# State-space stage: its first batch prepared between the experts of the last dense batch

## The diff under test

The preparation of the first state-space batch is cut into its turns, and these are run between the experts of the last dense batch, on TensorE, ScalarE and VectorE. The set-up of the state-space weights moves ahead of the first group of the second part, and the normalising of the first batch on GpSimd ahead of all gathers. The late adds get other turns. The buffers of the expert stage are laid out in another order.

```diff
-LATE_ADDS = (6, 13, 30)
+LATE_ADDS = (20, 28, 31)
...
+        beside(4 * expert + 1)
         if expert:
             second_layer(expert - 1)
         if d == 0:
             routing(2 * expert + 1)
+        beside(4 * expert + 3)
...
-    if f.dense:
+    if f.state_space:
+        next(f.state_space.tensor)
+        dense_tensor(pe, m, f, 1, Beside(f.state_space.tensor).until)
+    elif f.dense:
         dense_tensor(pe, m, f, 1)
...
# dense_scalar, behind the activations of each expert
+        beside(4 * expert + 3)
...
# sorted_scalar
+        if f.state_space and g == f.parts[0].groups:
+            next(f.state_space.scalar)
+    if f.state_space:
+        dense_scalar(act, m, f, 1, prepared_beside())
...
# sorted_vector
     def last_dense():
         for expert in range(E):
             if expert in DENSE_ADDS:
                 add(f.parts[0], f.parts[0].sorted[DENSE_ADDS[expert]])
+                if f.state_space and expert == 0:
+                    dve.wait_ge(f.added, f.base.added + 2)
+                    for r in range(3):
+                        dve.wait_ge(f.stored[r], ...)
+                    beside = Beside(state_space)
+            if f.state_space:
+                beside.until(min(4 * expert + 5, NG - 1))
             add_expert(1, expert)
         add_biases(1)
+        if f.state_space:
+            beside.until(NG - 1)
...
     for g in range(len(f.groups)):
         more = g + 4 < len(f.groups)
+        if f.state_space and g == f.parts[0].groups:
+            next(state_space)
...
# mamba_tensor
-    body((0, 0), None, None)
     yield
+    yield from prepare((0, 0), None)
+    yield NG
     rounds(pe, body, done=1)
...
# mamba_vector
+    beside = Beside(prepare((0, 0), None))
+    for n in range(NG):
+        yield n
+        beside.until(n)
+        if n == 12:
+            steps.begin((0, 0))
+            take_statistics(dve, nc, m, s, (0, 1), stage, steps)
+        adds.until(n)
     adds.until(NG)
-    yield
+    yield NG
     rounds(dve, body, done=1)
```

More of the change, by code:

```diff
@@ L342, in front_tensor, with dense_tensor @@
     ranks(pe, m, f, 0)
-def dense_tensor(pe, m, f, d):
+def dense_tensor(pe, m, f, d, beside=lambda turn: None):
     NB, unit, part = f.blocks, f.dense[d], f.parts[d]
@@ L486, in front_scalar, with dense_scalar @@
     exponentials(act, f, 0)
-def dense_scalar(act, m, f, d):
+def dense_scalar(act, m, f, d, beside=lambda turn: None):
     NB, unit = f.blocks, f.dense[d]
@@ L519, in activate, with prepared_beside, until @@
             act.activation(f.hid[:, g % 3, n, :], m.bank[2 + g % 3][:, n * P:(n + 1) * P], f.func, bias=bias).then_inc(f.hidden, 1)
+    def prepared_beside():
+        prepared = []
+        def until(turn):
+            if not prepared:
+                act.wait_ge(f.kept, f.dense[1].kept)
+                for r in range(3):
+                    act.wait_ge(f.stored[r], f.base.stored[r] + 16 * len(range(r, len(f.chunks), 3)))
+                prepared.append(Beside(f.state_space.scalar))
+            prepared[0].until(turn)
+        return until
     if f.dense:
@@ L784, in first_dense @@
             statistics_ahead()
+    if f.state_space:
+        state_space = mamba_vector(dve, nc, m, s, f.state_space, stage + 1, lambda: Beside(late_adds()))
+        f.state_space.vector = state_space
     def last_dense():
@@ L789, in last_dense @@
                 add(f.parts[0], f.parts[0].sorted[DENSE_ADDS[expert]])
+                if f.state_space and expert == 0:
+                    dve.wait_ge(f.added, f.base.added + 2)
+                    for r in range(3):
+                        dve.wait_ge(f.stored[r], f.base.stored[r] + 16 * len(range(r, len(f.chunks), 3)))
+                    beside = Beside(state_space)
+            if f.state_space:
+                beside.until(min(4 * expert + 5, NG - 1))
             add_expert(1, expert)
         add_biases(1)
+        if f.state_space:
+            beside.until(NG - 1)
     def late_adds():
@@ L840, in sorted_vector @@
     if f.state_space:
[L841 to L846, removed]
+        dve.wait_ge(f.added, f.base.added + BATCHES)
     else:
@@ L886, in gather @@
                 pool.wait_ge(f.gathered[b % 4], f.base.gathered[b % 4] + 16 * TILES * f.top * f.gathers_before(b))
-            if f.state_space and p == 1 and b == part.sorted[0]:
-                next(f.state_space.pool)
             for v in [part.sort_lane + k * part.sort_tiles + (b - part.sorted[0]) * TILES + t for t in range(TILES) for k in range(f.top)]:
@@ L922, in sorted_pool @@
             f.state_space.pool = mamba_pool(pool, nc, m, s, f.state_space, stage + 1)
+            next(f.state_space.pool)
         for p, part in enumerate(f.parts):
@@ L1779, in mamba_scalar @@
     act.wait_ge(f.rates_ready, 1)
+    yield
     steps = Steps(act, f.scalar_steps, 2)
@@ L1846, in body, with mamba_vector @@
                 front.until(NG + n)
-    body((0, 0), None, None)
-    yield
+    yield from prepare((0, 0))
+    yield NG
     rounds(act, body, done=1)
-def mamba_vector(dve, nc, m, s, f, stage, adds):
+def mamba_vector(dve, nc, m, s, f, stage, late_adds):
     dve.wait_ge(f.rate_exps, 1)
@@ L1867, in mamba_vector @@
     dve.wait_ge(f.rates_ready, 1)
+    yield
+    adds = late_adds()
     credit(dve, f.driven, 2)
@@ L1956, in body @@
                 front.until(NG + n)
-            if not now and not former:
-                adds.until(n)
-    body((0, 0), None, None)
+    beside = Beside(prepare((0, 0), None))
[6 more added lines that the diff above has]
+        adds.until(n)
     adds.until(NG)
-    yield
+    yield NG
     rounds(dve, body, done=1)
@@ L2353, in experts_plan @@
                 f.yg = tile(f"yg{n}", [P, sum(part.sort_lanes for part in f.parts), P])
+                if f.dense:
+                    f.dense_hid = tile(f"dense_hid{n}", [P, 2, blocks, S])
+                    f.gates_turned = tile(f"gates_turned{n}", [DENSE_ROWS, DENSE_UNITS, P])
+                    tokens = tile(f"tokens{n}", [P, 3, S])
                 f.ys = tile(f"ys{n}", [P, len(f.groups) if f.back else 12, P])
@@ L2360, in experts_plan @@
                 if f.dense:
-                    f.tokens[1] = tile(f"tokens{n}", [P, 3, S])
-                    f.dense_hid = tile(f"dense_hid{n}", [P, 2, blocks, S])
-                    f.gates_turned = tile(f"gates_turned{n}", [DENSE_ROWS, DENSE_UNITS, P])
+                    f.tokens[1] = tokens
                     f.dense_gates, f.bias = dense_gates, bias
@@ L2502, in _ @@
                         do(pe)
+                if n + 1 < len(stages) and stages[n + 1] == MAMBA:
+                    mamba.tensor = mamba_tensor(pe, nc, m, s, mamba, n + 1)
                 if stages[n] == HEADS:
@@ L2508, in _ @@
                     tensor(pe, nc, m, s, f, n)
-                if n + 1 < len(stages) and stages[n + 1] == MAMBA:
-                    mamba.tensor = mamba_tensor(pe, nc, m, s, mamba, n + 1)
-                    next(mamba.tensor)
                 if n + 1 < len(stages) and stages[n + 1] == HEADS:
@@ L2526, in _ @@
                 arrived(act, stages[n], n)
+                if n + 1 < len(stages) and stages[n + 1] == MAMBA:
+                    mamba.scalar = mamba_scalar(act, nc, m, s, mamba, n + 1)
                 if stages[n] == HEADS:
@@ L2532, in _ @@
                     scalar(act, nc, m, s, f, n)
-                if n + 1 < len(stages) and stages[n + 1] == MAMBA:
-                    mamba.scalar = mamba_scalar(act, nc, m, s, mamba, n + 1)
-                    next(mamba.scalar)
                 if n + 1 < len(stages) and stages[n + 1] == HEADS:
```

## The program it belongs to

```python
def _L1_ffn_ref(x, gate, W1, b1, W2, b2):
    raw_gate = softmax(einsum('btd,de->bte', x, gate))
    topk_scores, topk_idx = top_k(raw_gate, 2)
    ...
    h = relu(einsum('btd,edh->beth', x, W1) + b1)
    expert_out = einsum('beth,ehd->betd', h, W2) + b2
    return einsum('bte,betd->btd', gate_topk, expert_out)

def _mamba(x, ...):
    xin, z = split(einsum('bld,ed->ble', x, in_proj_w), 2)
    xin = silu(causal_conv_of_4_taps(xin) + conv_b)
    dt, Bmat, Cmat = split(einsum('bld,ed->ble', xin, x_proj_w), ...)
    delta = softplus(einsum('blr,dr->bld', dt, dt_proj_w) + dt_proj_b)
    deltaA = exp(delta * A)          # A = -exp(A_log), 16 states per channel
    deltaBu = delta * Bmat * xin
    hs = scan over l of (h = deltaA * h + deltaBu)
    y = (einsum('bldn,bln->bld', hs, Cmat) + xin * D) * silu(z)
    return einsum('bld,od->blo', y, out_proj_w)
```

## The kernel as it stood

| | before |
|---|---|
| median of 3 runs | 2082.9 us |
| the profiled execution | 2083.38 us |
| its span in the profile | 2081.6 us |
| TensorE busy | 1668.5 us (80%) |
| VectorE busy | 1583.5 us (76%) |
| ScalarE busy | 1076.1 us (52%) |
| GpSimd busy | 1012.5 us (49%) |

### Profiler output for the unedited kernel

How to read it: one execution, slowest core, us unless ns; L and a number is a source line. 1 busy time by engine, 2 the same in 40 slices (tenths; PEclk the granted TensorE clock), 3 DMA queues, 4 the chain that set the end, 5 groups by cost and what they waited for, 6 DMA issues and landing times. The chain is left out here.

```text
span 2081.6 us, 28314 instructions
## 1 busy us (share of the span) xinstructions
PE 1668.5 (80%) x8632; PEld 974.5 (47%) x8632; DVE 1583.5 (76%) x3206; ACT 1076.1 (52%) x1980; POOL 1012.5 (49%) x841
## 2 busy tenths in 40 slices
PE   5535984999999996894559895888988998886897
PEld 2314971233333322893347782443444443434785
DVE  6995557888888884454887564899899899998665
ACT  4441652566666676563882553445545544532363
POOL 5643781222121114473315472567667667573756
PEclk9665996899999998797779897999998999997998
DMA  9703224233333300233001440000000000000253
GB/s 251 98 0 42 75 80 81 37 42 46 48 48 43 42 13 22 58 90 99 0 1 59 127 110 16 1 0 1 1 0 0 0 0 0 0 1 0 74 144 103
DMA packets 132624, 96.44 MB, mean 46 GB/s; under 512 B 15368, under 2 KB 124976, under 8 KB 132368
## 3 DMA queue, kind: packets, MB, share of 16 engines
q1 hardware_dynamic: 121360, 72.02, 17.7%
q0 software_dynamic: 11136, 22.86, 3.6%
HBM read 37.87 MB, written 37.24 MB: 36 GB/s over the span
## 5 line engine op out<-in xcount | busy, mean ns | idle before, releaser
L1982 POOL TENSOR_TENSOR m_hc<-m_state,bc 128x512 f32<-128x512 f32 x256 | 352.7, 1379 | 197.9 <-DVE m_state L1916 197.9
L1342 DVE TENSOR_REDUCE maxima<-banks 128x1 f32<-128x512 f32 x512 | 320.3, 682 | 35.8 <-PE banks L1179 34.6
L1295 ACT ACTIVATE h_p<-banks 128x512 f32<-128x512 f32 x512 | 274.7, 597 | 111.0 <-PE banks L1187 109.1
L1916 DVE TENSOR_TENSOR_SCAN m_state<-banks,m_drive 128x512 f32<-128x512 f32 x256 | 312.5, 1221 | 24.4 <-ACT banks L1841 22.4
L1841 ACT ACTIVATE banks<-banks,rates 128x512 f32<-128x512 f32 x256 | 168.6, 661 | 300.8 <-PE banks L1678 300.1
L1179 PE MATMUL banks<-ks,qs 128*128 128x512 bf16 x512 | 205.1, 403 | 38.1 <-DMA qs<-nothing 24.0
L519 ACT ACTIVATE hid<-banks,slot 128x128 f32<-128x128 f32 x616 | 182.3, 366 | 102.5 <-PE banks L419 102.1
L419 PE MATMUL banks<-xt,slot 128*128 128x128 f32 x1232 | 185.5, 289 | 13.2 <-issue 9.5
L1187 PE MATMUL banks<-qs,ks 128*128 128x512 bf16 x512 | 191.5, 383 | 3.1 <-DMA qs<-h_less 1.4
L1669 PE MATMUL banks<-high,choose 128*128 128x512 f32 x256 | 142.9, 558 | 50.7 <-DVE m_drive L1910 31.1
L1910 DVE TENSOR_TENSOR m_drive<-banks,bc 128x512 f32<-128x512 f32 x256 | 173.6, 678 | 7.1 <-PE banks L1670 6.6
(11 more groups left out here) (557 smaller groups left out, 3301.4 us busy)
## 6 DMA issues: line engine op xcount, KB each, us to landing
qs<-part SPq DMA_DIRECT2D x144, 64.0 KB
ks<-part SPq DMA_DIRECT2D x144, 64.0 KB
xg<-sorted_x SPq DMA_DIRECT2D x28, 256.0 KB
sorted_y<-ys SPq DMA_DIRECT2D x28, 256.0 KB, 2.7
xg<-rows SPq DMA_DIRECT2D x20, 258.0 KB
t1w<-in_t1w SPq DMA_DIRECT2D x16, 256.0 KB, 5.7
yg<-home SPq DMA_DIRECT2D x16, 256.0 KB, 4.2
sorted_x<-zeros SPq DMA_DIRECT2D x2, 1984.0 KB, 10.1
```

The costliest lines, as they stand in the source:

```text
L1295: act.activation(f.p[:, slot % 2, j, :], m.bank[5 + item % SHIFTED_BANKS][:, :], ACT.Exp, scale=1.0 / math.sqrt(HD)).then_inc(f.exps, 1)
L1342: dve.reduce_max(f.maxima[:, tile, head:head + 1], m.bank[bank][:, :], AX_X).then_inc(f.ring_read, 1)
L1916: dve.tensor_tensor_scan(f.state[:, n % 4, :], m.bank[2 + n % 2][:, :], f.drive[:, n % 4, :], 0.0, ALU.mult, ALU.add).then_inc(f.states, 1)
L1982: pool.tensor_tensor(f.hc[:, n % 8, :], f.state[:, n % 4, :], f.bc[:, now[1] % 2, 1, :], ALU.mult).then_inc(f.weighed, 1)
```

## Measured

The kernel now needs 0.61% less time.

The changed kernel takes 2068.54 us (median of 6 runs, 2064.63 to 2071.13) against 2081.61 us before (median of 6, 2076.69 to 2084.46). The ratio is 0.9939, with a 95% interval of 0.9927 to 0.9952: 12.7 us less, between 10.0 and 15.2. 2064 us was predicted, with 2054 to 2074 as the range; as a change that was 19.2 us less, from 2082.9 us.

What follows compares the result with a forecast made beforehand. The prediction took the kernel as bound by unbroken TensorE work in the last dense batch, then by the preparation's engine-to-engine chain. Its sum was 2082.9 - 21.7 (earlier first drive) + 2.5 (set-up) = 2063.7 us, predicted as 2064, range 2054 to 2074.

Steps and rivals of the forecast that it cites:

- The direction and the floor: Joined last dense batch and preparation: only idle time goes; 30.6 + 16.6 = 47.2 us of TensorE work instead of 80.1.
- The set-up's cost: State-space weights' set-up, about 3.3 us of VectorE, moved between the two parts' groups where TensorE bounds: 2.5 us charged.
- the estimate of 11 us for turns in which engines wait for each other: Joined stretch, at its start and end: 11 us added to the floor, putting the first drive near 1285 us.
- the last batch's adds: VectorE's adds just ahead of the first drive, 3.87 us before the change, counted among the waits at the stretch's end.
- The way to the other side: Dense experts' adds and activations held back behind the chain, so lengths add up, plus set-up's stall: 2086 us; slower 0.02.

Runs made afterwards that it cites:

- the four test kernels: Changed kernel with interleaving undone (2075.56 us), late adds at turns 16, 17, 20 (2063.44), ScalarE's turn 26 held behind last expert's activations (2068.48), or both latter edits (2061.69).

## Looking back

### Why the prediction was right, and what it mis-sized

**Main cause.** The joined stretch of last dense batch and preparation, up to the first drive product of the scans, fell from 80.1 to 64.8 us, by 15.3 us, because idle time went, and the set-up's new place costs 2.3 us of it again; the kernel's 12.7 us are the difference. With the preparation left whole behind the dense batch, but the set-up of the weights moved ahead, the stretch was 71.3 us: 4.7 us came from TensorE no longer waiting for that set-up, and 4.1 us from its staying at the higher clock level through the transposes, the taps and the matmuls on w_in (granted clock 1.00 instead of 0.70 in the same 17 us). The remaining 6.5 us came with running the chain between the experts, the new turns of the late adds included (VectorE's adds of gathered results to `x` for the second part's batches). These turns were a bad choice: with the late adds in a wait of VectorE instead, the stretch was 57.6 us, so that there the chain between the experts was worth 13.7 us.

**The direction and the floor were right.** The forecast was that nothing but idle time goes, and that TensorE would be packed with 30.6 us of dense work and 16.6 us of preparation, 47.2 us. TensorE's packed work ran from 1228.90 to 1275.64 us, 46.7 us, in which the last expert's second layer and the biases are missing, 3.1 us at the higher clock level. Of the 46.7 us, 1.0 us were waits and 1.8 us were lost to a stretch at the lower level (1262 to 1265 us, granted clock 0.50), so that the work itself is 47.0 us at the higher level. The forecast took the matmuls at that pace, which is nearly right, but it didn't see that this pace and the earlier set-up need no interleaving: they gave 8.8 us of the stretch's 15.3 us without it.

**The set-up's cost was right.** 2.5 us were charged for the set-up between the groups of the two parts. VectorE's 31 results of the second part took 32.65 us before and 34.94 us after, 2.3 us more (from the start of the result ahead of them to the start of the last); in the four test kernels it was 34.66 to 35.12 us.

**The step that failed is the estimate of 11 us for turns in which engines wait for each other.** It measured 17.6 us (64.8 less 47.2), 6.6 us more, which is nearly all of what is missing between the 19.2 us forecast and the 12.7 us gained; the time still fell within the range, which was 10 us wide to each side. The forecast knew that the last batch's adds stood ahead of the first drive, but counted only those. In fact the new turns of the late adds put two batches' adds, 8.4 us, behind the logarithm, where VectorE already had the series (which takes the logarithm's place for small values), its low part (what rounding leaves of an input of the drive products) and the adds of four experts. All of it together is 20.9 us without an idle row. Eight of these adds took 6.11 us instead of 2.3, beside GpSimd's own low part and its normalising of the next batch. With the late adds at turns 16, 17 and 20, in VectorE's wait for expert 3, the stretch was 57.6 us, 10.4 us above the floor, and the kernel took 2063.4 us. That is close to the 11 us, but these were an estimate without a sum behind it, so how close it came is partly luck. That ScalarE's wait of 5.4 us for the series, which keeps TensorE idle for 4.1 us, would be the cause was tested and isn't so: with that step held back the stretch stayed at 64.8 us.

**The way to the other side**, that each expert's time and the chain's step would simply add up for 2086 us, did not come. VectorE and ScalarE did hold work back, but TensorE waited only 1.0 us in its 46.7 us of packed work; the one wait that reached it, 4.1 us ahead of the last expert's second layer, did not move the end.

**What stays open.** What the late adds lost beside GpSimd (6.11 instead of 2.3 us) is read from the rows and wasn't isolated by a run of its own. The test with the adds moved takes away their length and this loss together, and its gain in the stretch (7.2 us) is 1.2 us less than the 8.4 us of rows that it moved. The chain between the experts with the late adds at their old turns was not run, so the 6.5 us are not divided further. Why TensorE's clock fell in the packed stretch was not tested.

### What to carry to other kernels

Before a chain is cut up and run beside other work, look at what stands ahead of it: moving a set-up of a few microseconds out of the gap, so that TensorE doesn't fall idle and then run at the lower clock level, gave 8.8 us here, without any interleaving. The interleaving gave 6.5 us on top with side work in its tail, and 13.7 us with the side work elsewhere. When the chain runs beside other work, look for the engine that bounds the tail (here VectorE); side work on that engine belongs in its waits in the middle, and which wait is long enough is read from its timeline. A wait of another engine (here TensorE's 4.1 us) is no cause until taking it away moves the end.

### What the runs showed of the hardware

VectorE and GpSimd held each other up when both read SBUF. GpSimd's low part, which subtracts one SBUF tile from another, took 3.21 us in the changed kernel and 2.34 us before:

```profile
1278.65 3.21 POOL L2014 TENSOR_TENSOR low<-m_z_half,high 128x1024 fp32r<-128x1024 f32 x1 [17.01 <-ACT high L1857]
```

It was issued while VectorE's product of two SBUF tiles ran (L1935, 1278.42 to 1279.64 us). VectorE's adds of a gathered tile to `x`, both in SBUF, came next. The first of the eight took 2446 ns instead of 346:

```profile
1279.56 2.45 DVE L750 SCALAR_TENSOR_TENSOR x<-yg,front2gate,x 128x128 f32<-128x128 f32 x1
```

Two more took 1267 and 1123 ns, while GpSimd centred and scaled the next batch's tokens (1283.18 to 1285.52 us). Together that is the 3.8 us by which the eight exceed 2.3. The first ended at 1282.01 us, 0.15 us after GpSimd's low part (1281.86 us). With the late adds moved, GpSimd's low part (1281.10 to 1284.31 us, again behind the product of two SBUF tiles) had VectorE's low part of the inputs beside it, which reads one operand from PSUM; it took 1.23 us, as in the kernel before. The Trainium skill, "SBUF — State Buffer", section "SBUF: two separate sides", says that a VectorE instruction with two SBUF inputs and a GpSimd instruction that reads SBUF take turns on a shared pair of ports, and that the later one fully blocks. The trace agrees in both kernels for the low part and in the changed one for the first add. The slow add of 1267 ns and GpSimd's centring started within 0.1 us of each other (1283.09 and 1283.18 us), so for it the rows don't tell which was the later one.

TensorE's clock fell after idle stretches, but not only there: after 4.6 us idle in the kernel before the next 17 us had 0.70, and after 4.1 us idle in the changed kernel's tail the last expert's 16 matmuls took 3.78 us instead of 1.95. The first lies on the path and cost 4.1 us. The last expert's matmuls don't lie on it, since VectorE ends later, but the lower level lasted to the first drive, which started 1.58 us after the bias add's end. With the late adds moved the clock was back at 1.00 ahead of it (1286.7 to 1288 us), and it was 1.08 us.

It also fell in the packed stretch of the changed kernel:

```profile
1241.00:1257.00 16.00, 15.90 (x72) 9.08 (x72) 8.52 (x31) 7.22 (x12) 12.25 (x13) 1.00 0.20 50
1262.00:1263.00 1.00, 1.00 (x6) 1.00 (x6) 0.00 (x0) 0.97 (x2) 0.00 (x0) 0.50 0.23 66
```

From 1232 us to there TensorE had been idle for 0.21 us only; the last work before this expert's second layer was the delta matmuls (w_delta, 8*128). One expert's 16 matmuls took 3.44 us instead of 1.95, and with the late adds moved and in the two kernels with ScalarE's step held back the same rows took 2.99 to 3.36 us. No run tells what brought this fall about.
